# Changing the order of small operations at a tile's end, and one added operation on the row maximum, in a masked attention kernel

## The chip, the cores and the metric

One Trainium2 chip; the kernel runs on one core. The metric is device time in microseconds (us) of one execution, median of several runs. A change of under 0.2% is about what a measurement of this kernel can't tell from none.

## The reference

There are 8192 rows of 128 features, 8192 keys of 128 features, and an adjacency matrix of 8192 x 8192 integers.

```python
h = jnp.maximum(_layernorm(x, axis=-1), 0.0)
scores = jnp.einsum('nd,md->nm', h, ks)
scores = jax.nn.leaky_relu(scores, negative_slope=0.2)
scores = jnp.where(adj > 0, scores, -9e15)
attn = jax.nn.softmax(scores, axis=1)
out = x + jnp.einsum('nm,md->nd', attn, ks)
```

## The kernel before

The rows are taken in 64 tiles of 128. For one tile the 8192 keys are taken in 16 blocks of 512, and two blocks make a pair of 1024. Matmul operands are fp16 in two parts (hi and lo), so that three matmuls make one score block (L352 to L354) and two make each piece of the output (L378 with the hi part of the probabilities, L379 with the lo part).

The work on a block is this. TensorE (PE) makes negated scaled scores in one of four PSUM slots. VectorE (DVE) adds the mask to a pair and keeps the row minimum of it (`add_mask`, L591). ScalarE (ACT) applies the leaky slope (L445), and, once the whole row's minimum is known, the exponential (L452). The probabilities must then be transposed. Even blocks go over TensorE (L363), ACT makes the hi part (L460) and DVE the lo part (L600). Odd blocks go by DMA: ACT makes the hi half (L469), GpSimd (POOL) the lo half (L306), and SyncE (SP) issues a transposing DMA from `halves` to `turned` (L244), one of six slots.

Each engine has its own instruction stream, written out by hand and the same for each tile: `step(i, ...)` runs over `j` = 0 to 15. In step i at slot j, TensorE makes score block j of tile i+1, then works for tile i (or the end of tile i-1) a fixed number of slots behind: transposes 4 slots behind, output from even blocks 6 behind, output from DMA-turned blocks 10 behind. So the turned blocks 9, 11, 13 and 15 of a tile are consumed at slots 3, 5, 7 and 9 of the next step. The engines take their streams in order, and semaphores are all that holds them together.

Some small work per tile is fitted into the same streams. In each step i:

- DVE at j=5 takes the statistics of the row tile i+2, POOL at j=7 normalises it, and TensorE at j=12 transposes it (`transpose_h`, L330, into a part of `ps_out` that the finished tile i-1 has left: it waits for `out_ready`).
- DVE at j=14 splits it into `hT_hi` and `hT_lo` (`split_h`, L518 and L520). The first score block of tile i+2, at slot 0 of the next step, waits for `hT_ready`.
- DVE at j=15 masks the last pair and then forms the row maximum of tile i+1 (`minimum`: L606 row minimum, L609 leaky slope, L615 adds a constant LIFT); each waits for the one before. The exponentials of tile i+1 begin at slot 2 of the next step.
- DVE at j=10 finishes tile i-1 (`weigh` and `finish`, L622 to L636), and SP at j=11 stores it and loads the residual rows for tile i.
- SP at j % 4 == 1 issues one load of 1 MB of adjacency, and DVE at j % 4 == 0 turns such a load into a mask (L573). SP at odd j issues a transposing DMA: the one for block j-4.

Of the kernel before, what the change touches and what calls it, by code (L numbers as in the profile page):

```python
# [5 lines left out]
def gat_kernel(nc: bass.Bass, x: bass.AP, adj: bass.AP, ks: bass.AP, out: bass.AP):  # L6
    fp32 = mybir.dt.float32
# [3 lines left out]
    ALU = mybir.AluOpType  # L11
# [5 lines left out]
    P = 128  # L17
# [18 lines left out]
    T_LAG = 4  # L36
    OUT_LAG = 6
    HI_LAG = 2
    LO_LAG = 3
    TURN_LAG = 5  # L40
    ADD_LAG = 10

    BY_DMA = tuple(b for b in range(BLOCKS) if b % 2 == 1)
    BY_PE = tuple(b for b in range(BLOCKS) if b not in BY_DMA)

    EPS = 1e-5
    SLOPE = 0.2
    H_BITS, KEY_BITS = 10, 14
    LIFT = 7.99


    MASKED = -2.0 ** 100
# [4 lines left out]
    with ExitStack() as ctx:  # L57
        def sbuf(name, shape, dtype):
            return ctx.enter_context(nc.sbuf_tensor(name, shape, dtype))
# [4 lines left out]
        def sem(name):  # L64
            return ctx.enter_context(nc.semaphore(name))
# [37 lines left out]
        pair_min = sbuf("pair_min", [P, PAIRS], fp32)  # L103
        row_min = sbuf("row_min", [P, 1], fp32)
        plain_max = sbuf("plain_max", [P, 1], fp32)
        neg_max = sbuf("neg_max", [P, 2], fp32)
        row_sum = sbuf("row_sum", [P, 1], fp32)
        weight = sbuf("weight", [P, 1], fp32)
# [36 lines left out]
        leaky_ready = sem("leaky_ready")  # L145
        min_ready = sem("min_ready")
        plain_max_ready = sem("plain_max_ready")
        neg_max_ready = sem("neg_max_ready")
        probs_ready = sem("probs_ready")
        sum_ready = sem("sum_ready")  # L150
# [2 lines left out]
        T_hi_ready = sem("T_hi_ready")  # L153
        T_lo_ready = sem("T_lo_ready")
        half_hi_ready = sem("half_hi_ready")
        half_lo_ready = sem("half_lo_ready")
        turned_in = [sem(f"turned_in{s}") for s in range(D_SLOTS)]
        out_done = sem("out_done")
# [22 lines left out]

        def nth_pe(t, b):
            return t * len(BY_PE) + sum(c < b for c in BY_PE)

        def nth_dma(t, b):
            return t * len(BY_DMA) + sum(c < b for c in BY_DMA)
# [28 lines left out]
        @block.sync  # L215
        def _(sp):
            key_chunks = ks.rearrange("(c p) d -> p c d", p=P)

            def load_x(t):
                if t > 0:  # L220
                    sp.wait_ge(norm_ready, t)
                sp.dma_start(x_in[:, :], x[rows(t), :]).then_inc(x_loaded, 16)

            def load_residual(t):
                if t > 0:
                    sp.wait_ge(out_ready, t)
                sp.dma_start(x_res[:, :], x[rows(t), :]).then_inc(res_loaded, 16)

            def store(t):
                sp.wait_ge(out_ready, t + 1)  # L230
                sp.dma_start(out[rows(t), :], out_tile[:, :]).then_inc(stored, 16)

            def load_adj(q, k):
                if q > 0 or k >= 2:
                    sp.wait_ge(mask_ready, q * LOADS + k - 1)
                sp.dma_start(adj_in[:, k % 2, :], adj[rows(q), k * LOAD:(k + 1) * LOAD]) \  # L236
                    .then_inc(adj_loaded[k % 2], 16)

            def turn(t, b):
                n = nth_dma(t, b)  # L240
                sp.wait_ge(half_lo_ready, n + 1)
                if n >= D_SLOTS:
                    sp.wait_ge(turned_out_done, n - D_SLOTS + 1)
                sp.dma_start(turned[:, n % D_SLOTS, :, :], halves[:, n % R_SLOTS, :], transpose=True) \  # L244
                    .then_inc(turned_in[n % D_SLOTS], 16)

            load_x(0)
            for p in range(PAIRS):
                c = slice(p * PER_PAIR, (p + 1) * PER_PAIR)
                sp.dma_start(keys_in[:, c, :], key_chunks[:, c, :]).then_inc(keys_loaded[p], 16)  # L250
            load_adj(0, 0)
            load_adj(0, 1)
            load_x(1)
            load_residual(0)

            def step(i, odd, more, this, prev, ahead):
                for j in range(BLOCKS):
                    if j % 4 == 1:
                        q, k = divmod((i + 1) * LOADS + j // 4 + 2, LOADS)
                        if q < TILES:  # L260
                            load_adj(q, k)
                    for b in (0, 1):
                        turning = behind(i, j, TURN_LAG - b, BY_DMA, this, prev) if j % 2 == 1 else None
                        if turning:
                            turn(*turning)
                    if j == 10 and i + 3 < TILES:
                        load_x(i + 3)
                    if j == 11 and prev:
                        store(i - 1)
                        if i < TILES:  # L270
                            load_residual(i)

            steps(step)
            sp.wait_ge(stored, 16 * TILES)

        @block.gpsimd
        def _(pool):

            nc.gpsimd.memset(ident[:, :], 0.0).then_inc(zeroed, 1)
            nc.gpsimd.memset(ones[:, :], 1.0).then_inc(consts_ready, 1)  # L280
            nc.gpsimd.memset(minus_half[:, :], -0.5).then_inc(consts_ready, 1)
            nc.gpsimd.memset(keys[:, :, SUM:KW], 1.0).then_inc(consts_ready, 1)
            pool.wait_ge(zeroed, 1)
            nc.gpsimd.affine_select(out=ident[:, :], in_=ident[:, :], compare_op=ALU.not_equal, fill=1.0,
                                    base=0, pattern=[[-1, P]], channel_multiplier=1).then_inc(consts_ready, 1)
            pool.wait_ge(consts_ready, CONSTS)

            def normalise(t):

                pool.wait_ge(stats_ready, t + 1)  # L290
                nc.gpsimd.tensor_scalar(var_eps[:, :], mean_var[:, 1:2], EPS, 2.0 ** (-2 * H_BITS),
                                        ALU.add, ALU.mult).then_inc(eps_added, 1)
                pool.wait_ge(eps_added, t + 1)
                nc.gpsimd.tensor_tensor(rstd[:, :], var_eps[:, :], minus_half[:, :], ALU.pow) \
                    .then_inc(rstd_ready, 1)
                pool.wait_ge(rstd_ready, t + 1)
                if t > 0:
                    pool.wait_ge(hT_done, t)
                nc.gpsimd.tensor_scalar(x_norm[:, :], x_in[:, :], mean_var[:, 0:1], rstd[:, 0:1],
                                        ALU.subtract, ALU.mult).then_inc(norm_ready, 1)  # L300

            def split_half_lo(t, b):
                n = nth_dma(t, b)
                pool.wait_ge(half_hi_ready, n + 1)
                half = halves[:, n % R_SLOTS, :]
                nc.gpsimd.tensor_tensor(half[:, BLOCK:2 * BLOCK], probs(t, b), half[:, 0:BLOCK], ALU.subtract) \  # L306
                    .then_inc(half_lo_ready, 1)

            normalise(0)

            def step(i, odd, more, this, prev, ahead):
                for j in range(BLOCKS):
                    for b in (0, 1):
                        split = behind(i, j, LO_LAG - b, BY_DMA, this, prev) if j % 2 == 1 else None
                        if split:
                            split_half_lo(*split)
                    if j == 7 and ahead:
                        normalise(i + 2)

            steps(step)  # L320

        @block.tensor
        def _(pe):
# [83 lines left out]
            def step(i, odd, more, this, prev, ahead):  # L407
                for j in range(BLOCKS):
# [8 lines left out]
                    added = behind(i, j, ADD_LAG, BY_DMA, this, prev)  # L417
                    if added:
                        output_turned(*added)
                    if j == 12 and ahead:  # L420
                        transpose_h(i + 2, odd)

            steps(step)
# [2 lines left out]
        def _(act):  # L426
# [51 lines left out]
            def step(i, odd, more, this, prev, ahead):  # L478
                for j in range(BLOCKS):
# [10 lines left out]
                        leaky(i + 1, j // 2 - 1)  # L490
                    if i == -1 and j % 2 == 1:
                        split_keys_hi(j // 2)
                    split = behind(i, j, HI_LAG, BY_DMA, this, prev)
                    if split:
                        split_half_hi(*split)
                    split = behind(i, j, T_LAG, BY_PE, this, prev)
# [6 lines left out]
        def _(dve):  # L503
# [93 lines left out]
            def split_probs_lo(t, b):  # L597
# [2 lines left out]
                nc.vector.tensor_tensor(probsT_lo[:, n % T_SLOTS, :], ps_T[:, n % 2, :], probsT_hi[:, n % T_SLOTS, :],  # L600
                                        ALU.subtract).then_inc(T_lo_ready, 1)

            def minimum(q):

                dve.wait_ge(masked_ready, (q + 1) * PAIRS)
# [4 lines left out]
                                               in1=row_min[:, :], op0=ALU.mult, op1=ALU.min) \  # L610
                    .then_inc(plain_max_ready, 1)
                dve.wait_ge(plain_max_ready, q + 1)
                if q > 1:
                    dve.wait_ge(probs_ready, (q - 1) * PAIRS)
                nc.vector.tensor_scalar(neg_max[:, q % 2:q % 2 + 1], plain_max[:, :], LIFT, None, ALU.add) \  # L615
                    .then_inc(neg_max_ready, 1)

            def weigh(t, odd):
# [26 lines left out]
            def step(i, odd, more, this, prev, ahead):  # L645
                for j in range(BLOCKS):
# [11 lines left out]
                    split = behind(i, j, T_LAG, BY_PE, this, prev)  # L658
                    if split:
                        split_probs_lo(*split)  # L660
                    if ahead:
                        if j == 5:
                            statistics(i + 2)
                        if j == 14:
                            split_h(i + 2, odd)
                    if prev and j == 10:
                        weigh(i - 1, 1 - odd)
                        finish(i - 1, 1 - odd)

# [24 lines left out]
```

## Time and profile before

| | |
|---|---|
| median of 3 runs | 1679.05 us (1676.96 to 1680.63) |
| the profiled execution: its time | 1680.63 us |
| its span, first to last instruction | 1678.8 us |
| busy share of the span: PE, ACT, DVE, POOL | 96%, 96%, 89%, 45% |
| mean granted TensorE clock | 0.996 |
| moved by DMA | 421.91 MB, 251 GB/s |

The span is from the first to the last instruction; the time of an execution holds a little more. The trace gives the start and the duration of each instruction. Matmuls overlap, so the pitch of one to the next, not the duration, is what each costs; the same holds for two instructions of DVE or ACT that don't wait for each other. "Idle before" is how long the engine had nothing to do ahead of an instruction, with the instruction that released it.

### The profile page before, as it was taken

The page shows a single profiled execution, that of the slowest core. Times are in us where ns is not written, and L with a number is a line of the kernel's source. Part 1 is how long each engine was busy: PE and PEld are TensorE (multiplying, and loading weights), DVE is VectorE, ACT ScalarE, POOL GpSimd, SP SyncE. Part 2 cuts the span into 40 slices and gives each one's busy share as a digit, 9 for nine tenths or more (in the row PEclk, how much of TensorE's full clock was granted, in tenths as well). Part 3 has the DMA queues.
Part 4 walks back from the last instruction along what each step waited for, and adds up shares of the span by engine and source line. Part 5 has one row for each costly group of instructions (what it writes and reads, how often), then busy time and mean ns, then how long its engine had stood idle before and what let it go on. Part 6 is the DMA issues. An engine that isn't in the chain of part 4 may idle for free.

```text
span 1678.8 us, 37420 instructions
## 1 busy us (share of the span) xinstructions
PE 1617.8 (96%) x13442; PEld 1180.4 (70%) x13442; DVE 1501.4 (89%) x2528; ACT 1611.6 (96%) x2081; POOL 755.6 (45%) x713
## 2 busy tenths in 40 slices
PE   5799999999999999999999999999999999999998
PEld 3477776767776777777777777777767777777776
DVE  7999898989998998988999898999988989898995
ACT  6899999999999999999999999999999999999998
POOL 1344444444454444544445444444444444444443
PEclk8999999999999999999999999999999999999999
DMA  7799999999999999999999999999999999999996
GB/s 209 199 260 248 256 260 249 249 250 266 259 257 249 247 270 252 258 251 257 261 262 247 262 257 260 266 263 257 261 247 258 264 249 265 244 265 261 265 258 130
DMA packets 613686, 421.91 MB, mean 251 GB/s; under 512 B 547968, under 2 KB 580736, under 8 KB 580736
## 3 DMA queue, kind: packets, MB, share of 16 engines
q1 hardware_dynamic: 613504, 419.53, 106.7%
q8 instruction: 109, 1.79, 0.4%
q14 instruction: 73, 0.60, 0.1%
HBM read 281.02 MB, written 4.19 MB: 170 GB/s over the span
## 4 chain that ended last, share of the span: by engine, by line
PE 43%; ACT 13%; DMA 10%; issue 4%; DVE 2%; SPq 1%; POOL 1%; ACTq 0%; POOLq 0%; DVEq 0%
PE ps_out L378 12%; DMA turned<-halves 10%; PE ps_T L363 6%; PE ps_scores L352 6%; PE ps_out L379 6%; PE ps_scores L354 6%; PE ps_scores L353 6%; ACT scores L452 4%; ACT scores L445 4%; ACT halves L469 3%; POOL halves L306 1%; ACT probsT_hi L460 1%; SPq L244 1%; DVE scores L591 1%; SPq L236 0%
## 5 line engine op out<-in xcount | busy, mean ns | idle before, releaser
L306 POOL TENSOR_TENSOR halves<-scores,halves 128x512 f16<-128x512 f32 x512 | 609.0, 1189 | 865.7 <-ACT halves L469 865.7
L591 DVE CUSTOM_DVE_ANT_0 scores<-ps_scores,mask,minus_scale 128x1024 f32<-128x1024 f32 x512 | 653.5, 1276 | 1.7 <-PE ps_scores L354 0.7
L452 ACT ACTIVATE scores<-scores,neg_max 128x1024 f32<-128x1024 f32 x512 | 582.5, 1138 | 0.0
L445 ACT ACTIVATE scores<-scores 128x1024 f32<-128x1024 f32 x512 | 537.8, 1050 | 12.8 <-DVE pair_min L591 9.7
L600 DVE TENSOR_TENSOR probsT_lo<-ps_T,probsT_hi 128x512 f16<-128x512 f32 x512 | 351.5, 687 | 136.2 <-ACT probsT_hi L460 136.1
L378 PE MATMUL ps_out<-keys,turned 128*128 128x258 f16 x1984 | 388.4, 274 | 26.0 <-DMA turned<-halves 25.7
L352 PE MATMUL ps_scores<-keysT_hi,hT_hi 128*128 128x512 f16 x1024 | 389.8, 381 | 16.3 <-DVE keysT_lo L557 9.4
L378 PE MATMUL ps_out<-keys,probsT_hi 128*128 128x258 f16 x2048 | 398.8, 274 | 6.0 <-issue 4.3
L354 PE MATMUL ps_scores<-keysT_hi,hT_lo 128*128 128x512 f16 x1024 | 390.0, 381 | 0.0
L353 PE MATMUL ps_scores<-keysT_lo,hT_hi 128*128 128x512 f16 x1024 | 389.8, 381 | 0.0
L573 DVE TENSOR_SCALAR mask<-adj_in 128x2048 bf16<-128x2048 int32 x256 | 380.1, 1485 | 0.0
L379 PE MATMUL ps_out<-keys,probsT_lo 128*128 128x130 f16 x2048 | 371.6, 218 | 0.0
L379 PE MATMUL ps_out<-keys,turned 128*128 128x130 f16 x1984 | 360.9, 218 | 0.0
L469 ACT ACTIVATE halves<-scores 128x512 f16<-128x512 f32 x512 | 317.7, 620 | 18.0 <-DMA turned<-halves 17.7
L363 PEld LDWEIGHTS ps_T<-ident,scores 128*128 128x128 f32 x2048 | 256.3, 142 | 97.1 <-issue 0.5
L460 ACT ACTIVATE probsT_hi<-ps_T 128x512 f16<-128x512 f32 x512 | 305.6, 597 | 17.2 <-PE ps_T L363 10.9
L363 PE MATMUL ps_T<-ident,scores 128*128 128x128 f32 x2048 | 307.8, 273 | 0.2 <-ACT scores L452 0.2
L378 PEld LDWEIGHTS ps_out<-keys,turned 128*128 128x128 f16 x1984 | 191.9, 97 | 122.1 <-DMA turned<-halves 48.5
L379 PEld LDWEIGHTS ps_out<-keys,turned 128*128 128x128 f16 x1984 | 195.0, 98 | 53.2
L378 PEld LDWEIGHTS ps_out<-keys,probsT_hi 128*128 128x128 f16 x2048 | 198.0, 97 | 30.3 <-issue 7.8
L379 PEld LDWEIGHTS ps_out<-keys,probsT_lo 128*128 128x128 f16 x2048 | 201.2, 98 | 5.6
L354 PEld LDWEIGHTS ps_scores<-keysT_hi,hT_lo 128*128 128x128 f16 x1024 | 100.2, 98 | 122.7 <-issue 2.4
(51 smaller groups left out, 704.9 us busy)
## 6 DMA issues: line engine op xcount, KB each, us to landing
adj_in<-in_adj_dram SPq DMA_DIRECT2D x256, 1024.0 KB, 6.0
turned<-halves SPq DMA_TRANSPOSE x512, 6.3
x_in<-in_x_dram SPq DMA_DIRECT2D x64, 64.0 KB, 5.4
keys_in<-in_L_gnn_ks_dram SPq DMA_DIRECT2D x8, 512.0 KB, 7.3
x_res<-in_x_dram SPq DMA_DIRECT2D x64, 64.0 KB, 2.6
out_dram<-out_tile SPq DMA_DIRECT2D x64, 64.0 KB, 2.2
```

What stands on the lines that cost most here:

```text
L306: nc.gpsimd.tensor_tensor(half[:, BLOCK:2 * BLOCK], probs(t, b), half[:, 0:BLOCK], ALU.subtract) \
L352: nc.tensor.matmul(dst, hT_hi[:, odd, :], keysT_hi[:, cols(b)], start=True, stop=False)
L353: nc.tensor.matmul(dst, hT_hi[:, odd, :], keysT_lo[:, cols(b)], start=False, stop=False)
L354: nc.tensor.matmul(dst, hT_lo[:, odd, :], keysT_hi[:, cols(b)], start=False, stop=True) \
L363: mm = nc.tensor.transpose(ps_T[:, n % 2, k * P:(k + 1) * P], probs(t, b)[:, k * P:(k + 1) * P], ident[:, :])
L378: nc.tensor.matmul(o[:, 0:KW], hi_part, keys[:, c, :], start=(b == FIRST and k == 0), stop=False)
L379: return nc.tensor.matmul(o[:, D:KW], lo_part, keys[:, c, D:KW], start=False, stop=False)
L445: nc.scalar.activation(s, s, ACT.Prelu, alpha=1.0 / SLOPE).then_inc(leaky_ready, 1)
L452: nc.scalar.activation(s, s, ACT.Exp, bias=neg_max[:, t % 2:t % 2 + 1], scale=-SLOPE) \
L469: nc.scalar.activation(halves[:, n % R_SLOTS, 0:BLOCK], probs(t, b), ACT.Copy) \
L573: nc.vector.tensor_scalar(mask[:, k % 2, :], adj_in[:, k % 2, :], 0, MASKED, ALU.is_le, ALU.mult) \
L591: nc.vector.tensor_tensor_reduce(out=score_pair(q, p), in0=ps_scores[:, slots, :].rearrange("p s k -> p (s k)"), in1=mask[:, (p // 2) % 2, ...
```

## The change

Four small operations of each tile move to later slots of their engine's stream: `transpose_h` from j=12 to j=13, `split_h` from j=14 to j=15 (where it comes behind `add_mask` and `minimum` of that slot), `weigh` and `finish` from j=10 to j=11 (behind that slot's `add_mask`), and the store and the residual load from j=11 to j=13 (behind that slot's turn). `minimum` gets one operation more, on one value per row: it tests whether the square of `plain_max` is below 2^44 and gives 1 or 0, which is then multiplied with the constant LIFT; LIFT goes from 7.99 to 9.70. A path that would give some of the hi halves to DVE is written, but its list of blocks is empty (`if False`), so that all of them stay on ACT and nothing is issued for it.

```diff
+    HI_DVE_LAG = 3
+    HI_ON_DVE = tuple(b for b in BY_DMA if False)
+    HI_ON_ACT = tuple(b for b in BY_DMA if b not in HI_ON_DVE)
...
-    LIFT = 7.99
+    LIFT = 14 * 0.6931471805599453
+    LIFT_BELOW = 2.0 ** 22
...
@@ sync, step @@
-                    if j == 11 and prev:
+                    if j == 13 and prev:
                         store(i - 1)
                         if i < TILES:
                             load_residual(i)
...
@@ gpsimd, split_half_lo @@
-                pool.wait_ge(half_hi_ready, n + 1)
+                if b in HI_ON_DVE:
+                    pool.wait_ge(half_hi_dve_ready, nth_dve(t, b) + 1)
+                else:
+                    pool.wait_ge(half_hi_ready, nth_act(t, b) + 1)
...
@@ tensor, step @@
-                    if j == 12 and ahead:
+                    if j == 13 and ahead:
                         transpose_h(i + 2, odd)
...
@@ scalar, step @@
-                    split = behind(i, j, HI_LAG, BY_DMA, this, prev)
+                    split = behind(i, j, HI_LAG, HI_ON_ACT, this, prev)
...
@@ vector, minimum @@
                 dve.wait_ge(plain_max_ready, q + 1)
+                nc.vector.tensor_scalar(lift[:, :], plain_max[:, :], plain_max[:, 0:1], LIFT_BELOW ** 2,
+                                        ALU.mult, ALU.is_lt) \
+                    .then_inc(lift_ready, 1)
+                dve.wait_ge(lift_ready, q + 1)
                 if q > 1:
                     dve.wait_ge(probs_ready, (q - 1) * PAIRS)
-                nc.vector.tensor_scalar(neg_max[:, q % 2:q % 2 + 1], plain_max[:, :], LIFT, None, ALU.add) \
+                nc.vector.scalar_tensor_tensor(out=neg_max[:, q % 2:q % 2 + 1], in0=lift[:, :], scalar=LIFT,
+                                               in1=plain_max[:, :], op0=ALU.mult, op1=ALU.add) \
                     .then_inc(neg_max_ready, 1)
...
@@ vector, step @@
+                    split = behind(i, j, HI_DVE_LAG, HI_ON_DVE, this, prev)
+                    if split:
+                        split_half_hi(*split)
                     if ahead:
                         if j == 5:
                             statistics(i + 2)
-                        if j == 14:
+                        if j == 15:
                             split_h(i + 2, odd)
-                    if prev and j == 10:
+                    if prev and j == 11:
                         weigh(i - 1, 1 - odd)
                         finish(i - 1, 1 - odd)
```

## Rows read from the trace of the kernel before

**Rows 1.** The page's head and its first part: busy time and share by engine.
```profile
span 1678.8 us, 37420 instructions
PE 1617.8 (96%) x13442; PEld 1180.4 (70%) x13442; DVE 1501.4 (89%) x2528; ACT 1611.6 (96%) x2081; POOL 755.6 (45%) x713
```

**Rows 2.** Timeline of DVE, `hT_lo` of three tiles: start, us, engine, line.
```profile
102.40 0.29 DVE L520 SCALAR_TENSOR_TENSOR hT_lo<-ps_out,hT_hi 128x128 f16<-128x128 f32 x1
...
842.53 0.29 DVE L520 SCALAR_TENSOR_TENSOR hT_lo<-ps_out,hT_hi 128x128 f16<-128x128 f32 x1
...
1625.61 0.29 DVE L520 SCALAR_TENSOR_TENSOR hT_lo<-ps_out,hT_hi 128x128 f16<-128x128 f32 x1
```

**Rows 3.** Timeline of PE and DVE where one tile's scores end, 817 to 820 us.
```profile
817.03 0.38 PE L354 MATMUL ps_scores<-keysT_hi,hT_lo 128*128 128x512 f16 x1
...
818.03 0.39 PE L352 MATMUL ps_scores<-keysT_hi,hT_hi 128*128 128x512 f16 x1
...
817.37 0.28 DVE L518 TENSOR_SCALAR hT_hi<-ps_out 128x128 f16<-128x128 f32 x1
817.68 0.29 DVE L520 SCALAR_TENSOR_TENSOR hT_lo<-ps_out,hT_hi 128x128 f16<-128x128 f32 x1
817.89 1.27 DVE L591 CUSTOM_DVE_ANT_0 scores<-ps_scores,mask,minus_scale 128x1024 f32<-128x1024 f32 x1
...
819.21 0.16 DVE L606 TENSOR_REDUCE row_min<-pair_min 128x1 f32<-128x8 f32 x1
...
819.60 0.15 DVE L615 TENSOR_SCALAR neg_max<-plain_max 128x1 f32<-128x1 f32 x1
819.68 1.23 DVE L573 TENSOR_SCALAR mask<-adj_in 128x2048 bf16<-128x2048 int32 x1
```

**Rows 4.** Timeline of the start: a mask addition that waited for TensorE.
```profile
26.60 0.63 PE L354 MATMUL ps_scores<-keysT_hi,hT_lo 128*128 128x512 f16 x1
...
27.27 1.28 DVE L591 CUSTOM_DVE_ANT_0 scores<-ps_scores,mask,minus_scale 128x1024 f32<-128x1024 f32 x1 [0.57 <-PE ps_scores L354]
```

**Rows 5.** The waits of PE: us in total, times, longest us.
```profile
PE ps_out L378 <- DMA turned<-halves: 25.7, 34, 2.1
```

**Rows 6.** Timeline of PE: a tile's first score, waits for turned blocks at slots 3 and 7.
```profile
152.92 0.39 PE L352 MATMUL ps_scores<-keysT_hi,hT_hi 128*128 128x512 f16 x1
...
158.91 0.28 PE L378 MATMUL ps_out<-keys,turned 128*128 128x258 f16 x1 [0.34 <-DMA turned<-halves]
...
166.31 0.28 PE L378 MATMUL ps_out<-keys,turned 128*128 128x258 f16 x1 [1.08 <-DMA turned<-halves]
...
262.53 0.28 PE L378 MATMUL ps_out<-keys,turned 128*128 128x258 f16 x1 [2.09 <-DMA turned<-halves]
...
263.21 0.38 PE L352 MATMUL ps_scores<-keysT_hi,hT_hi 128*128 128x512 f16 x1
...
1456.50 0.28 PE L378 MATMUL ps_out<-keys,turned 128*128 128x258 f16 x1 [1.56 <-DMA turned<-halves]
...
1538.21 0.28 PE L378 MATMUL ps_out<-keys,turned 128*128 128x258 f16 x1 [0.80 <-DMA turned<-halves]
```

**Rows 7.** Timeline of SP's DMA issues around the store, and POOL's half for block 9.
```profile
813.97 0.57 SPq L231 DMA_DIRECT2D out_dram<-out_tile  x1
...
815.05 0.44 SPq L236 DMA_DIRECT2D adj_in<-in_adj_dram  x1
815.60 5.29 SPq L244 DMA_TRANSPOSE turned<-halves  x2
...
812.00 1.17 POOL L306 TENSOR_TENSOR halves<-scores,halves 128x512 f16<-128x512 f32 x1 [1.17 <-ACT halves L469]
```

**Rows 8.** Timeline of PE and DVE around the finish, slots 10 to 12.
```profile
810.77 0.38 PE L354 MATMUL ps_scores<-keysT_hi,hT_lo 128*128 128x512 f16 x1
...
811.10 0.21 DVE L622 TENSOR_SCALAR row_sum<-ps_out,key_scale 128x1 f32<-128x1 f32 x1
...
812.27 1.27 DVE L591 CUSTOM_DVE_ANT_0 scores<-ps_scores,mask,minus_scale 128x1024 f32<-128x1024 f32 x1
```

More of the change, by code:

```diff
@@ L105, in gat_kernel @@
         plain_max = sbuf("plain_max", [P, 1], fp32)
+        lift = sbuf("lift", [P, 1], fp32)
         neg_max = sbuf("neg_max", [P, 2], fp32)
@@ L147, in gat_kernel @@
         plain_max_ready = sem("plain_max_ready")
+        lift_ready = sem("lift_ready")
         neg_max_ready = sem("neg_max_ready")
@@ L155, in gat_kernel @@
         half_hi_ready = sem("half_hi_ready")
+        half_hi_dve_ready = sem("half_hi_dve_ready")
         half_lo_ready = sem("half_lo_ready")
@@ L183, in nth_pe, with nth_dve, nth_act @@
             return t * len(BY_PE) + sum(c < b for c in BY_PE)
+        def nth_dve(t, b):
+            return t * len(HI_ON_DVE) + sum(c < b for c in HI_ON_DVE)
+        def nth_act(t, b):
+            return t * len(HI_ON_ACT) + sum(c < b for c in HI_ON_ACT)
         def nth_dma(t, b):
@@ L601, in split_probs_lo, with split_half_hi @@
                                         ALU.subtract).then_inc(T_lo_ready, 1)
+            def split_half_hi(t, b):
+                n = nth_dma(t, b)
+                dve.wait_ge(probs_ready, t * PAIRS + b // 2 + 1)
+                if n >= R_SLOTS:
+                    m = n - R_SLOTS
+                    dve.wait_ge(turned_in[m % D_SLOTS], 16 * (m // D_SLOTS + 1))
+                nc.vector.tensor_copy(halves[:, n % R_SLOTS, 0:BLOCK], probs(t, b)).then_inc(half_hi_dve_ready, 1)
             def minimum(q):
```

## The prediction

> **What bounds the kernel now.** I read the page's first part, then the rhythm of the tiles, then the timeline where one tile's scores end, then the waits.
>
> TensorE and ScalarE are both busy for 96% of the span and VectorE for 89% [rows 1]. Such shares can't say which of them ends last, so the rhythm is the next thing to look at. From one `hT_lo` to the next an undisturbed tile takes 842.53 - 817.68 = 24.85 us [rows 2, 3]. The 60 tiles between 102.40 and 1625.61 [rows 2] take 1523.21 us, where 60 x 24.85 would be 1491.0: 32.2 us lie in disturbed tiles. Ahead of 102.40 the keys are still being split, and there VectorE sets the pace.
>
> The second view is the end of a tile. The last matmul of score block 15 (L354) starts at 817.03. TensorE then has only the turned block 5 to do, and starts the next tile's first score 1.00 us later, at 818.03 [rows 3]. That score needs `hT_lo`, which starts at 817.68 and takes 0.29, so it ends at 817.97: TensorE comes 0.06 behind it. So `split_h` is already just in time. It can be, because at j=14 VectorE does it ahead of the mask addition (817.89).
>
> The third view is the waits. In the steady stretch TensorE waits for little but turned blocks that land late: 25.7 us in 34 waits, the longest 2.1 [rows 5]. I sorted those of the timeline by their distance from the tile's first score: of 33 (25.3 us) 17 stand at slot 3, 14.7 us together (first 158.91, which is 6.0 us behind the first score at 152.92, last 1456.50), and 11 at slot 7, 8.4 us (first 166.31, last 1538.21) [rows 6]. The other 5 (2.2 us) stand at slots 11 and 15.
>
> **The change part by part.**
>
> *`split_h` behind `add_mask` and `minimum`.* This makes a new chain. The next tile's first score waits for `hT_lo`; that is now queued on VectorE behind `minimum`, that behind the mask addition of the last pair, and that waits for score block 15, whose last matmul TensorE issues only 1.00 us ahead of the score that waits (itself and a turned block). TensorE takes its stream in order, so nothing else can fill the time. The sum, in the tile of [rows 3]:
>
> - The mask addition can start when block 15 is done. At the start of the kernel one waited for just that: matmul at 26.60, of 0.63, and the addition at 27.27, so 0.04 behind the matmul's end [rows 4]. Here: 817.03 + 0.38 + 0.04 = 817.45. VectorE is free at 817.37, where `hT_hi` started before.
> - To the row minimum: 819.21 - 817.89 = 1.32 us.
> - Row minimum to the old `neg_max`: 819.60 - 819.21 = 0.39, two dependent operations on one value per row, 0.195 each.
> - The added test is a third of that kind: 0.20.
> - From `neg_max` to an instruction that doesn't wait for it: 819.68 - 819.60 = 0.08.
> - `hT_hi` to `hT_lo` 0.31, `hT_lo` start to TensorE 0.35 (817.68 to 818.03).
>
> Together 817.45 + 1.32 + 0.39 + 0.20 + 0.08 + 0.31 + 0.35 = 820.10, against 818.03: **2.07 us later per tile**. All of it is on the path that sets the end, since TensorE has no slack there.
>
> How often: 62 boundaries, into tiles 2 to 63. The one into tile 1 lies where VectorE is busy without a pause with the keys, and a late TensorE costs nothing there. 62 x 2.07 = 128.3 us.
>
> The operation with the least certain price is the added test, as the trace shows none of its form. Below it is the 0.08 of an operation that nothing waits for, above it twice the dependent pitch, 0.39. I take 0.20, the dependent pitch, since `neg_max` waits for it. The ends are 7.4 us less and 11.8 us more over 62 tiles. The Trainium skill ("VectorE: DVE Perf Modes", "The DRAIN you can't avoid") says that a chain with a semaphore after each operation took as long as one without, the pipeline being emptied after each anyway. Here the trace differs: 0.195 to a waiting operation, 0.08 to one that doesn't wait [rows 3]. By that rule the `hT_hi` behind `neg_max` would come no sooner than a waiting one, 0.12 later, and the sum would be 7 us longer.
>
> *What else the stop holds up.* ScalarE's hi part of the even block at slot 0 waits for TensorE's transposes, which stand behind the late score, so ScalarE stops as long. The whole pipeline shifts by one amount, and no engine gets a second delay: with 26.92 us per tile VectorE and ScalarE, both within 24.85 before, have 2 us to spare. The mask for the next pairs starts behind `hT_lo` at about 819.97, 0.3 later than 819.68, and SP's adjacency load at slot 1 waits for it; the first score pair of the new tile is later by 2.07, which covers this.
>
> *What the stop gives back.* A turned block used at slot 3 or 7 is block 9 or 13 of the tile before. Its halves are made ahead of the boundary and it is used behind it, so the stop gives its transfer 2.07 us more. The longest wait was 2.09 [rows 6]. So the waits at slots 3 and 7 go: (14.7 + 8.4) of 25.3 us, 91%. I take 91% of the 32.2 us of disturbed tiles, **29 us back**, because the stretch of a tile that a record of a wait doesn't show comes from the same late block. The bounds are nothing and 32.2.
>
> *Store and residual load behind the turn.* The store and the residual load take SP's queue from 813.97 to 815.05, and the turn of block 9 is issued behind them and an adjacency load at 815.60, though POOL had its half ready at 812.00 + 1.17 = 813.17 [rows 7]. It now goes 1.08 earlier. That is the block used at slot 3, so it helps the same waits that the stop already removes: nothing on top. The store finds its tile finished by then, and the residual isn't used for most of a tile.
>
> *`weigh` and `finish` behind the mask addition at j=11.* Score block 11 is done at 810.77 + 0.42 = 811.19; the addition can start then, not at 812.27, and the four small operations (812.27 - 811.10 = 1.17) come behind it [rows 8]. VectorE is 0.1 us later at slot 12, and makes that good in its next wait for ScalarE: nothing. `transpose_h` at j=13 waits for the finish, which ends at about 811.19 + 1.2 + 1.2 = 813.6; it stands behind score block 13, which ends two slots (3.1 us) ahead of block 15, at about 814.3: nothing, and it is itself work only moved.
>
> *LIFT and the empty list.* A larger constant changes values and not durations; the empty list issues nothing.
>
> **The sum.** 1678.8 + 128.3 - 29 = 1778 us of span. The profiled execution took 1680.63, 1.8 more than its span, and the median of the runs, 1679.05, lies 0.25 above the span. So the median after is about **1778 us**, 5.9% slower.
>
> **The rivals.**
>
> 1. *The stop comes, but late transfers stay late.* For it: SP's queue is one stream with a load of 1 MB in front of just these turns, and if lateness came from its backlog a longer tile wouldn't cure it. Against it: 33 of the 60 tiles had no wait for a turned block at all, so there is no standing backlog. It gives 1678.8 + 128.3, and 0.25: 1807 us.
> 2. *The clock falls at each stop.* TensorE's pitch at the start of the kernel is that of its lower level (0.63 us for a matmul that later takes 0.38) [rows 3, 4]. If the pair of blocks behind each stop ran at half speed, it would cost its time (24.85 / 8 = 3.1 us) again: 62 x 3.1 = 192, 1970 us. Against it: behind the longest wait, 2.09 us, the next score took 0.38 at once [rows 6], and the new stop is no longer. The Trainium skill ("TensorE: Matmul & The Clock Gate", "What's actually happening") has the clock follow how busy the array was lately, which is the mechanism of this rival.
> 3. *Faster.* The turn of block 9 is issued 1.08 sooner, and the 14.7 us at slot 3 go, while the stop costs nothing: 1664 us. That needs 2.07 us of work in TensorE's stream between block 15 and the next tile's score, beyond the turned block; the stream has none, so it decides only if I misread the order of VectorE's stream.
> 4. *The change does nothing*, 1679 us: only if the moved split weren't on the path, against its 0.06 us of distance now.
>
> **How the numbers follow.** The forecast has 0.83, rival 1 0.11, rival 2 0.02, rival 3 0.02, rival 4 0.02. The forecast's own bounds: all 32.2 us back and the test at 0.08, 1768; the test at 0.39, 1790. The range reaches up to rival 1's 1807, and below to 1766. A measurement of this kernel can't tell 0.2% from no change: faster 0.02, same 0.02, slower 0.96.
>
> **What would show it.** In the profile after, the waits should have TensorE's L352 waiting for `hT_lo` some 62 times, a little over 2 us each, 130 us or more; an undisturbed tile should take 26.92 us; `hT_hi` should follow `neg_max` by 0.08; the waits for turned blocks should shrink to under 4 us, at slots 11 and 15; ScalarE should wait for TensorE's transposes once a tile; the granted clock should stay near 0.996. The forecast is wrong if VectorE's mask addition at j=15 starts much before or after the end of block 15, or if the turned blocks are late at other slots.

## The result and the profile after

The changed kernel took 1803.15 us (1802.79 to 1808.38, 4 runs), the kernel before 1678.01 us (1675.47 to 1680.63, 4 runs). The ratio is 1.0753, with an interval of 1.0726 to 1.0779: 7.5% slower. The forecast was 1778 us, in a range of 1766 to rival 1's 1807; without rival 1 its own bounds were 1768 and 1790.

The profiled execution has a span of 1802.2 us. The page's head and first part, against [rows 1]:

```profile
span 1802.2 us, 37484 instructions
PE 1617.3 (90%) x13442; PEld 1185.6 (66%) x13442; DVE 1564.4 (87%) x2592; ACT 1606.0 (89%) x2081; POOL 750.0 (42%) x713
```

TensorE does the same work, 1617 us of it, in 123 us more time: what was added is waiting, not work. The 64 instructions more are the added tests. The waits say for what (us in total, times, longest):

```profile
ACT probsT_hi L476 <- PE ps_T L379: 161.9, 65, 4.1
PE ps_scores L368 <- DVE hT_lo L536: 154.1, 63, 3.6
...
PE ps_out L394 <- DMA turned<-halves: 0.5, 1, 0.5
```

TensorE waits for `hT_lo` 63 times, 2.45 us in the mean and 2.40 in the median (the two longest, 3.6 and 3.4, are in the first tiles). ScalarE stops with it. The 25.7 us of waits for turned blocks [rows 5] are 0.5. The lines carry new numbers: 368 was 352, 394 was 378, 607 was 591, 633 was 609, 643 was 615.

The timeline of the end of one tile, TensorE, then VectorE, then GpSimd, against [rows 3]:

```profile
869.76 0.38 PE L370 MATMUL ps_scores<-keysT_hi,hT_lo 128*128 128x512 f16 x1
...
873.21 0.39 PE L368 MATMUL ps_scores<-keysT_hi,hT_hi 128*128 128x512 f16 x1 [2.40 <-DVE hT_lo L536]
...
870.17 1.28 DVE L607 CUSTOM_DVE_ANT_0 scores<-ps_scores,mask,minus_scale 128x1024 f32<-128x1024 f32 x1
...
871.50 0.16 DVE L630 TENSOR_REDUCE row_min<-pair_min 128x1 f32<-128x8 f32 x1
871.70 0.47 DVE L633 SCALAR_TENSOR_TENSOR plain_max<-row_min 128x1 f32<-128x1 f32 x1
872.21 0.21 DVE L637 TENSOR_SCALAR lift<-plain_max 128x1 f32<-128x1 f32 x1
872.45 0.16 DVE L643 SCALAR_TENSOR_TENSOR neg_max<-lift,plain_max 128x1 f32<-128x1 f32 x1
872.53 0.29 DVE L534 TENSOR_SCALAR hT_hi<-ps_out 128x128 f16<-128x128 f32 x1
872.86 0.29 DVE L536 SCALAR_TENSOR_TENSOR hT_lo<-ps_out,hT_hi 128x128 f16<-128x128 f32 x1
...
871.00 1.16 POOL L322 TENSOR_TENSOR halves<-scores,halves 128x512 f16<-128x512 f32 x1 [2.03 <-ACT halves L485]
```

Follow the chain: block 15's last matmul at 869.76, the mask addition at 870.17, the minimum, `hT_hi` at 872.53, `hT_lo`, and TensorE's next score at 873.21, 3.45 us behind the start of that last matmul. Before, the same distance was 1.00. One operation is unlike [rows 3]: `plain_max` takes 0.47 us, not 0.16, and ends at 872.17, where GpSimd's subtraction ends (871.00 + 1.16 = 872.16).

From one `hT_lo` to the next, 55 of 60 tiles take 27.29 to 27.31 us, against 24.85 [rows 2, 3]. The 60 tiles from 108.34 to 1748.89 take 1640.55, 27.34 each: only 2.6 us lie above 60 x 27.30, where 32.2 lay in disturbed tiles before. So the account closes: 62 boundaries x (27.30 - 24.85) = 151.9, less 29.6 no longer lost in disturbed tiles, is 122.3, against 1802.2 - 1678.8 = 123.4 measured.

### The profile page after: what moved, and what is told of

The parts are those of the page before. It is cut to its first block and busy times, and to the rows that moved or that the text cites. A ratio compares the mean times of both kernels' runs of the same rounds, so it can differ in the third digit from the quotient of the medians.

```text
span 1802.2 us, 37484 instructions
## 1 busy us (share of the span) xinstructions
PE 1617.3 (90%) x13442; PEld 1185.6 (66%) x13442; DVE 1564.4 (87%) x2592; ACT 1606.0 (89%) x2081; POOL 750.0 (42%) x713
## 5 line engine op out<-in xcount | busy, mean ns | idle before, releaser
L322 POOL TENSOR_TENSOR halves<-scores,halves 128x512 f16<-128x512 f32 x512 | 596.5, 1165 | 995.0 <-ACT halves L485 995.0
L589 DVE TENSOR_SCALAR mask<-adj_in 128x2048 bf16<-128x2048 int32 x256 | 390.1, 1524 | 0.1
L368 PEld LDWEIGHTS ps_scores<-keysT_hi,hT_hi 128*128 128x128 f16 x1024 | 98.9, 97 | 198.8 <-DVE hT_lo L536 168.7
```

The costliest lines, as they stand in the source:

```text
L368: nc.tensor.matmul(dst, hT_hi[:, odd, :], keysT_hi[:, cols(b)], start=True, stop=False)
L589: nc.vector.tensor_scalar(mask[:, k % 2, :], adj_in[:, k % 2, :], 0, MASKED, ALU.is_le, ALU.mult) \
```

## The experiments

Ten kernels, in three groups, each with its own runs of the kernel before: 1674.29 us in the median for experiments 1 to 4, 1676.82 for 5 and 6, 1674.77 for 7 to 10. Ratios are to those.

**1. The changed kernel with the query split alone back at slot 14.**

```diff
-                        if j == 15:
+                        if j == 14:
                             split_h(i + 2, odd)
```

> The changed kernel with the query split alone back at slot 14, ahead of the last mask addition. Theory (all of the loss is the new chain from block 15 over the mask addition and the minimum to the query split): tiles of 24.85 us again and 1664 to 1680 us, the lower end if the earlier turn of block 9 removes the waits at slot 3. Rival (the later finish, the later store or the added operation cost something of their own): part of the 124 us stays, above 1690 us.

Measured: 1654.37 us, ratio 0.9881 (0.9854 to 0.9909), span 1655.2. The whole loss goes with this one line, and the rest of the change is 1.2% faster than the kernel before. Undisturbed tiles take 24.85 us, as before; the waits for turned blocks are down to 5.7 us:

```profile
PE ps_out L394 <- DMA turned<-halves: 5.7, 11, 1.2
```

The time lies below the 1664 us that stood as the lower end: more came back than the waits at slot 3.

**2. The kernel before with the query split alone at slot 15.**

```diff
-                        if j == 14:
+                        if j == 15:
                             split_h(i + 2, odd)
```

> The kernel before with the query split alone moved to slot 15, nothing else changed. Theory: the chain is there without the added operation of 0.24 us, so a tile of 27.30 - 0.24 = 27.06 us and about 1802.2 - 62 x 0.24 = 1787 us of span. Rival (the other moves carry a good part of the loss): clearly under 1770 us.

Measured: 1800.3 us, ratio 1.0752 (1.0725 to 1.078), span 1797.4. The rival is out: this line alone makes the loss. The tile is 27.05 us, as expected (27.06). The span is 10 us above what was expected, and the cause shows in the list of tiles: 9 of 60 take 28.6 to 28.7 us. Behind the stop of such a tile the matmuls run at the clock's lower level (see 4). That the time comes so near the changed kernel's 1803 us is chance: the nine tiles cost about 15 us (9 x 1.6) in place of the 15 us of the test that isn't there.

**3. The changed kernel with the split behind the mask addition and ahead of the minimum.**

```diff
                         if p == PAIRS - 1:
+                            if ahead:
+                                split_h(i + 2, odd)
                             minimum(i + 1)
...
-                        if j == 15:
-                            split_h(i + 2, odd)
```

> The changed kernel with the query split at slot 15 behind the mask addition, but ahead of the minimum. Theory: the start of the next tile's score then waits for the mask addition and the split alone: 870.17 + 1.29 + 0.33 + 0.35 = 872.14 instead of 873.21 in the traced tile, 1.07 us less per tile, 62 x 1.07 = 66 us, about 1736 us. Rival (something else than the order on VectorE ends the stop, for example the matmuls of block 15 or ScalarE): less than 30 us gained.

Measured: 1729.71 us, ratio 1.0329 (1.0303 to 1.0355), span 1728.0. TensorE, VectorE and GpSimd in one tile:

```profile
862.28 0.38 PE L370 MATMUL ps_scores<-keysT_hi,hT_lo 128*128 128x512 f16 x1
...
864.58 0.39 PE L368 MATMUL ps_scores<-keysT_hi,hT_hi 128*128 128x512 f16 x1 [1.24 <-DVE hT_lo L536]
...
862.70 1.28 DVE L607 CUSTOM_DVE_ANT_0 scores<-ps_scores,mask,minus_scale 128x1024 f32<-128x1024 f32 x1
...
863.91 0.29 DVE L534 TENSOR_SCALAR hT_hi<-ps_out 128x128 f16<-128x128 f32 x1
864.23 0.29 DVE L536 SCALAR_TENSOR_TENSOR hT_lo<-ps_out,hT_hi 128x128 f16<-128x128 f32 x1
...
864.62 0.16 DVE L633 SCALAR_TENSOR_TENSOR plain_max<-row_min 128x1 f32<-128x1 f32 x1
...
863.53 1.16 POOL L322 TENSOR_TENSOR halves<-scores,halves 128x512 f16<-128x512 f32 x1 [2.04 <-ACT halves L485]
```

The tile takes 26.15 us. So of the 2.45 us per boundary the mask addition has 26.15 - 24.85 = 1.30 and the minimum 27.30 - 26.15 = 1.15; 62 x 1.15 = 71 us, a little more than the 66 forecast, against 73 between the two medians. `hT_lo` lies under GpSimd's subtraction here and takes its 0.29 all the same; one of its inputs is in PSUM.

**4. The changed kernel with `plain_max` from one tensor input.**

```diff
-                nc.vector.scalar_tensor_tensor(out=plain_max[:, :], in0=row_min[:, :], scalar=SLOPE,
-                                               in1=row_min[:, :], op0=ALU.mult, op1=ALU.min) \
+                nc.vector.tensor_scalar(plain_max[:, :], row_min[:, :], SLOPE, row_min[:, 0:1],
+                                        ALU.mult, ALU.min) \
```

> The changed kernel with plain_max formed by a tensor_scalar, which reads row_min once as a tensor and once as a value per row, in place of scalar_tensor_tensor with two tensor inputs from SBUF. The values are the same. Theory (the operation takes 0.47 us instead of 0.16 because two tensor inputs in SBUF have to wait until GpSimd's subtraction ends, at 872.16 in the traced tile): about 0.21 us as the added test, the next operation 0.24 behind it, 0.27 less per tile, 62 x 0.27 = 17 us, about 1786 us. Rival (0.47 us has nothing to do with the second input): 1803 us as before, the new form as long.

Measured: 1802.58 us, ratio 1.0764 (1.0731 to 1.0796), span 1800.9. By the time alone the theory has fallen. The trace says otherwise. First `plain_max` and GpSimd's subtraction over it, then `hT_lo`, then TensorE:

```profile
870.60 1.15 POOL L322 TENSOR_TENSOR halves<-scores,halves 128x512 f16<-128x512 f32 x1 [2.03 <-ACT halves L485]
...
871.30 0.21 DVE L633 TENSOR_SCALAR plain_max<-row_min 128x1 f32<-128x1 f32 x1
871.55 0.21 DVE L637 TENSOR_SCALAR lift<-plain_max 128x1 f32<-128x1 f32 x1
...
845.16 0.29 DVE L536 SCALAR_TENSOR_TENSOR hT_lo<-ps_out,hT_hi 128x128 f16<-128x128 f32 x1
872.20 0.29 DVE L536 SCALAR_TENSOR_TENSOR hT_lo<-ps_out,hT_hi 128x128 f16<-128x128 f32 x1
...
869.36 0.38 PE L370 MATMUL ps_scores<-keysT_hi,hT_lo 128*128 128x512 f16 x1
872.55 0.61 PE L368 MATMUL ps_scores<-keysT_hi,hT_hi 128*128 128x512 f16 x1 [2.14 <-DVE hT_lo L536]
872.95 0.63 PE L369 MATMUL ps_scores<-keysT_lo,hT_hi 128*128 128x512 f16 x1
873.38 0.63 PE L370 MATMUL ps_scores<-keysT_hi,hT_lo 128*128 128x512 f16 x1
```

`plain_max` takes 0.21 us in all 64 tiles, though it lies inside such a subtraction in 62 of them, and the tile is 872.20 - 845.16 = 27.04 us, 0.26 less. But behind this stop the matmuls take 0.61 to 0.63 us, not 0.38: TensorE was granted its lower level of 1.2 GHz (the granted clock is 0.50 of the full one from 872.5 to 875.7 us, and 1.00 from 869 to 872). Nine of 60 tiles took 28.6 to 28.9 us for it, 1.6 us over, and a tenth stop of this kind lies behind the last `hT_lo`, at 1746 us; 10 x 1.6 is 16 us, and 62 x 0.26 is 16. One gain was eaten by another loss of its size.

**5. The same, with one more dependent operation in the chain.**

```diff
+                nc.vector.tensor_scalar(spare[:, :], lift[:, :], plain_max[:, 0:1], 1.0,
+                                        ALU.mult, ALU.mult) \
+                    .then_inc(spare_ready, 1)
+                dve.wait_ge(spare_ready, q + 1)
```

> The kernel with plain_max from one tensor input, and one more small operation in the chain of the minimum: a third dependent one, which writes a value that nothing uses. Theory (the one tensor input took 0.26 us off each tile, 27.04 us, and ten stops in 60 were followed by half-speed matmuls, 1.6 us each, which took the gain away): tiles of 27.04 + 0.24 = 27.28 us, as long as in the changed kernel, and a time of about 1802 us if the clock falls as seldom as there (two or so), up to 1817 us if it falls at ten stops again. Rival (the half-speed matmuls belong to the new form of plain_max): ten falls again whatever the length.

Measured: 1802.96 us, ratio 1.0758 (1.0736 to 1.0781), span 1800.6. All 60 tiles take 27.29 to 27.30 us, and none shows score matmuls of over 0.5 us. The rival falls: the half-speed matmuls don't belong to the new form. With a stop longer by 0.25 us per tile there were none, and the time was the same.

**6. One tensor input, and the minimum without the test.**

```diff
-                nc.vector.tensor_scalar(lift[:, :], plain_max[:, :], plain_max[:, 0:1], LIFT_BELOW ** 2,
-                                        ALU.mult, ALU.is_lt) \
-                    .then_inc(lift_ready, 1)
-                dve.wait_ge(lift_ready, q + 1)
...
+                nc.vector.tensor_scalar(neg_max[:, q % 2:q % 2 + 1], plain_max[:, :], LIFT, None, ALU.add) \
```

> The changed kernel with plain_max from one tensor input and without the added test (the old neg_max, a constant added). Theory: tiles of 27.04 - 0.24 = 26.80 us, the stop about 1.9 us; 1770 us if no clock falls follow, up to 1785 us if ten do. Rival (the two savings in the chain are not additive, another wait ends the stop): tiles of 27.04 us.

Measured: 1771.61 us, ratio 1.0571 (1.0553 to 1.0589), span 1769.5. The tile is 26.80 us, and one of 60 has slow matmuls; its stop is 2.25 us, where the others have 1.90. The savings add up, 0.26 and 0.24 per tile.

**7. The kernel before with the store and the residual load alone at slot 13.**

```diff
-                    if j == 11 and prev:
+                    if j == 13 and prev:
                         store(i - 1)
```

> The kernel before with the store and the residual load alone moved from slot 11 to slot 13, behind that slot's turn. Theory (the turn of block 9 leaves 1.08 us sooner, and this is what made the changed kernel with the split at slot 14 1.2% faster than the kernel before): about 1655 us, with most waits for turned blocks at slot 3 gone. Rival (the later finish does it, by giving the mask addition of slot 11 its place): 1674 to 1679 us.

Measured: 1655.11 us, ratio 0.9885 (0.9857 to 0.9913), span 1651.2. The theory holds: this one move has the 1.2% of experiment 1. SP's queue and `hT_lo` in one tile:

```profile
823.99 0.57 SPq L236 DMA_DIRECT2D adj_in<-in_adj_dram  x1
824.67 1.24 SPq L244 DMA_TRANSPOSE turned<-halves  x1
825.95 0.61 SPq L231 DMA_DIRECT2D out_dram<-out_tile  x1
826.47 0.29 DVE L520 SCALAR_TENSOR_TENSOR hT_lo<-ps_out,hT_hi 128x128 f16<-128x128 f32 x1
826.60 0.46 SPq L227 DMA_DIRECT2D x_res<-in_x_dram  x1
```

The store now stands behind the turn. Over 59 tiles the turn of block 9 starts 2.48 us ahead of `hT_lo` in the median (824.67 to 826.47, 1.80, in this tile), against 1.26 before: 1.2 earlier, about the 1.08 that the store and the load took in [rows 7]. A single tile doesn't show this, as the distance differs from tile to tile (it was 815.60 to 817.68, 2.08, in the tile of [rows 7]). What remains of the waits:

```profile
PE ps_out L378 <- DMA turned<-halves: 3.4, 5, 1.6
```

**8. The kernel before with the finish at slot 11 and the transpose of h at 13.**

```diff
-                    if prev and j == 10:
+                    if prev and j == 11:
...
-                    if j == 12 and ahead:
+                    if j == 13 and ahead:
```

> The kernel before with weigh and finish moved from slot 10 to slot 11 and the transpose of h from slot 12 to 13, nothing else. Theory: no change, the spare time of VectorE ahead of slot 14 takes it up, and the store behind it waits a little longer on SP: 1674 to 1682 us. Rival (this move is what gains): about 1655 us.

Measured: 1678.32 us, ratio 1.0016 (1.0001 to 1.0031), undisturbed tiles 24.85 us. The interval lies just above 1, but the difference is under the 0.2% that can be told from no change.

**9. The kernel before with the added test alone.**

```diff
+                nc.vector.tensor_scalar(lift[:, :], plain_max[:, :], plain_max[:, 0:1], LIFT_BELOW ** 2,
+                                        ALU.mult, ALU.is_lt) \
+                    .then_inc(lift_ready, 1)
+                dve.wait_ge(lift_ready, q + 1)
...
-                nc.vector.tensor_scalar(neg_max[:, q % 2:q % 2 + 1], plain_max[:, :], LIFT, None, ALU.add) \
+                nc.vector.scalar_tensor_tensor(out=neg_max[:, q % 2:q % 2 + 1], in0=lift[:, :], scalar=LIFT,
+                                               in1=plain_max[:, :], op0=ALU.mult, op1=ALU.add) \
```

> The kernel before with the added test and the new constant in the minimum alone. The split is ahead of it, so it lies off the path to the next score: no change within 0.2%, tiles of 24.85 us. Rival (VectorE has no time to spare): 62 x 0.24 = 15 us slower.

Measured: 1679.66 us, ratio 1.0017 (0.9996 to 1.0038), undisturbed tiles 24.85 us. Off the path the operation costs nothing that can be measured. On the path it is 0.24 us per tile, the difference between experiments 4 and 6 (27.04 - 26.80).

**10. The kernel before with the store at slot 13 and the split at slot 13.**

```diff
-                    if j == 11 and prev:
+                    if j == 13 and prev:
                         store(i - 1)
...
-                        if j == 14:
+                        if j == 13:
                             split_h(i + 2, odd)
```

> The kernel before with the store and the residual load at slot 13 and the query split one slot earlier, at 13, behind that slot's mask addition; the rest is as before. Theory: besides the gain of the store, TensorE no longer waits for hT_lo at the tile's end (about 0.10 us per tile), so tiles of 24.75 us and about 6 us under the store alone, 1649 us. Rival (the split at slot 13 delays the lo part of slot 14 and TensorE waits for that instead, or waits for turned blocks take the 0.1 us): equal to the store alone.

Measured: 1651.28 us, ratio 0.986 (0.9834 to 0.9886), span 1649.8. It is faster than both kernels. Whether it beats the store alone can't be told, as the intervals overlap. Theory and rival are each right by half: most undisturbed tiles take 24.73 us, 0.12 less, but the waits for turned blocks are 9.0 us against 3.4, and the mean of 60 tiles is 24.91 against 24.92 us.

## Why the prediction was right, and where it was not

The way and the mechanism came as forecast, but the measured 1803 us lies above the forecast's own bounds of 1768 to 1790. It lies in the stated range only because that was drawn up to rival 1's 1807, and rival 1's mechanism did not happen. That part was luck.

- **The new chain** is right in its place and its steps. Experiment 2 makes it with one line, experiment 1 removes it with one line, experiment 3 splits it in two. The mask addition started 0.03 us behind the matmul's end (0.04 forecast), `hT_hi` 0.08 behind `neg_max`, TensorE 0.35 behind the start of `hT_lo`. One reading ahead of the sum was not exact: TensorE did not merely come 0.06 behind `hT_lo` in the kernel before. Its weight load already waited there for `hT_lo`, and with the split one slot earlier the tile is 0.12 shorter (experiment 10). The sum isn't touched by this, as it took those 0.35 as a step of the chain.

```profile
818.03 0.10 PEld L352 LDWEIGHTS ps_scores<-keysT_hi,hT_hi 128*128 128x128 f16 x1 [0.17 <-DVE hT_lo L520]
```

- **Its size was the term that missed:** 2.07 us per boundary forecast, 27.30 - 24.85 = 2.45 measured; 62 x 0.38 = 24 us, which is the distance between 1778 and 1803. From the row minimum to `neg_max`, with the test between, the sum had 0.39 + 0.20 = 0.59; the trace has 872.45 - 871.50 = 0.95. Of these 0.36 us, 0.31 are `plain_max`, priced at the 0.16 that it took in its old place. There it started 1.13 us behind the start of GpSimd's subtraction of 1.16, as that ended (819.40 against 818.27 below, and 1.14 in the median of the tiles). With `split_h` no longer ahead of the mask addition it starts 0.70 behind it (871.70 - 871.00), well inside. Experiment 4 shows it by the operation's duration: with one tensor input it takes 0.21 under the same subtraction. The added test has 0.05 more than the 0.20 forecast (its own duration is 0.21, not 0.15), and `hT_hi` to `hT_lo` 0.02. `plain_max` and the subtraction in the kernel before, in the tile of [rows 3]:

```profile
819.40 0.16 DVE L609 SCALAR_TENSOR_TENSOR plain_max<-row_min 128x1 f32<-128x1 f32 x1
...
818.27 1.16 POOL L306 TENSOR_TENSOR halves<-scores,halves 128x512 f16<-128x512 f32 x1 [1.85 <-ACT halves L469]
```

- **What the stop gives back** is right in its mechanism: 29 us forecast, 29.6 measured, and the waits for turned blocks at 0.5 us. That the sizes agree so closely is in part chance. The forecast left 9% in waits at slots 11 and 15; those went too, and of the 2.6 us that stayed, 1.65 are one tile with slow matmuls. Rival 1, by which late transfers stay late, gave 1807 us and lies near the measured time, but by the wrong way: those waits are gone. The nearness of a total is no evidence for a mechanism.
- **The store** was forecast to add nothing on top of the stop, and experiment 2 bears this out: without the store's move its waits for turned blocks were gone too. Without the stop it is worth 1.2% (experiment 7). Rival 3 had this at 14.7 us. It is more, 20 us by the medians (1674.77 - 1655.11), I take it since the waits of all slots shrank (3.4 us left of 25.7), and with them the part of a disturbed tile that no recorded wait shows.
- **The finish and the transpose at later slots, and the test off the path,** cost nothing that can be told from no change (experiments 8 and 9). The empty list was not run alone; experiment 1 has it with all of these and the store's move, and takes 1654.37 us, where the store's move alone takes 1655.11.
- **The clock** was rival 2. In the changed kernel the granted clock falls to 0.50 at three stops: of 3.63 us (its end at 49.9), 3.37 (79.9) and 2.77 (1529.0). The first lies where VectorE sets the pace, and costs next to nothing; the tiles of the other two take 28.79 and 28.95 us in place of 27.30, about 3 us together. The argument against the rival, one stop of 2.09 us with no slow matmul behind it, was too thin: experiments 2 and 4 have stops of 2.14 us with them.
- **Dependent and independent operations.** The changed kernel again has 0.08 us from `neg_max` to `hT_hi`, which doesn't wait for it, and 0.20 from `row_min` to `plain_max`, which does. The Trainium skill ("VectorE: DVE Perf Modes", "The DRAIN you can't avoid") says that the next operation does not start until the pipeline is empty, but adds that one that is not held starts earlier. The prediction took only the first half of this; the 0.08 agrees with the second.

## What to carry to other kernels

Before an operation moves in an engine's stream, ask which semaphore now stands between it and its consumer. Here a split that had its input at hand was queued behind a mask addition that waits for the consumer's own engine, and a gain of 1.2% elsewhere was buried under a loss of 9%. A duration read in one place need not hold beside other neighbours: look at what runs on the engine that shares a path with it. And where parts of a change lie in different queues, time each alone: the store's move was the good part.

## What the runs showed of the hardware

- An operation of VectorE on one value per row, with two tensor inputs in SBUF, took 0.47 us instead of 0.16 and ended with GpSimd's subtraction, within 0.02 us of it in each of the 62 tiles where it started under one. With one tensor input in SBUF and a value per row (experiment 4) it wasn't held, nor was `hT_lo` in experiment 3, an operation of the same kind (SCALAR_TENSOR_TENSOR) with one of its inputs in PSUM. The Trainium skill ("SBUF — State Buffer", "SBUF: two separate sides") says that VectorE and GpSimd share a pair of ports which one instruction holds to its end, and that a VectorE operation with two SBUF inputs needs it; the trace agrees, 872.17 against 872.16. The mask operations, with one input, show a kin of it. In the changed kernel, past 100 us, all 122 that start under a subtraction take 1.85 us, and all others 1.22. Two of the kernel before:

```profile
813.48 1.22 DVE L573 TENSOR_SCALAR mask<-adj_in 128x2048 bf16<-128x2048 int32 x1
...
824.93 1.85 DVE L573 TENSOR_SCALAR mask<-adj_in 128x2048 bf16<-128x2048 int32 x1
...
824.54 1.16 POOL L306 TENSOR_TENSOR halves<-scores,halves 128x512 f16<-128x512 f32 x1 [1.91 <-ACT halves L469]
```

- Stops of TensorE of one length were followed by a granted clock of 0.50, and matmuls of 0.6 us, in some tiles and not in others: with stops of 2.14 us (to 2.19) behind 9 in experiment 2 and 10 in experiment 4, six to eight tiles apart, 1.6 us each. In the other kernels it is seen at most once past the first tiles: in the changed kernel and in experiment 6, each time behind a stop longer than that kernel's usual one (2.77 against 2.40 us, 2.25 against 1.90); never in experiment 5, with 2.39, and in experiment 3, with 1.24. So the length of the stop alone doesn't settle it, as 2.39 and 2.40 us are longer than 2.14. What does, the runs leave open; that the slow tiles come at nearly even distances suggests that the moment of the stop counts, which was not tried by itself.
